# The output bias and the remaining expert weights are requested after the first two tiles' rows have been turned

### What does this kernel compute?

```python
x_flat = x.reshape(-1, Cc)
logits = jnp.einsum('tc,ec->te', x_flat, router_w)
probs = jax.nn.softmax(logits, axis=-1)
top_w, top_idx = jax.lax.top_k(probs, K)            # K = 2 of E = 8
top_w = top_w / (jnp.sum(top_w, axis=-1, keepdims=True) + 1e-09)
h = jax.nn.relu(jnp.einsum('tc,efc->tef', x_flat, w1) + b1[None])
y = jnp.einsum('tef,ecf->tec', h, w2) + b2[None]
sel = jnp.take_along_axis(y, top_idx[:, :, None], axis=1)
out = jnp.einsum('tkc,tk->tc', sel, top_w)
```

### What does the change do?

SyncE waits for the turns of tiles 0 and 1 (`t_done` at 2) before it requests the output bias `b2`, the weights of experts 5 to 7, and, behind them in its order, the first two raw pieces. The wait stands in both layers; `b2` and the raw pieces exist in layer 0 alone. The bias `b1` is requested as before.

```diff
@@ -1335,6 +1335,8 @@
 
             if layer == 0:
                 sp.dma_start(b1[:], a["b1"]).then_inc(w_kept[0], 16)
+            sp.wait_ge(t_done, 2)
+            if layer == 0:
                 sp.dma_start(b2[:], a["b2"].partition_broadcast(P)).then_inc(w_kept[1], 16)
             for e in range(AHEAD, E):
                 bring_home(sp, g, layer, e)
```

### What did one profiled run look like?

One profiled execution on the slowest core, in us unless ns is written; L12 is line 12 of the kernel. 1 busy time (PEld: TensorE's weight loads), 2 busy tenths in 40 slices (PEclk: granted clock), 3 DMA queues, 4 the chain that ended last, 5 costly groups with the idle time before them and its releaser, 6 DMA issues. The chain is left out here.

```text
span 1672.9 us, 36937 instructions
## 1 busy us (share of the span) xinstructions
PE 1475.3 (88%) x12752; PEld 1098.7 (66%) x12752; DVE 1025.3 (61%) x1887; ACT 837.3 (50%) x1583; POOL 668.4 (40%) x495
## 2 busy tenths in 40 slices
PE   6799798898898569999999996999978579999996
PEld 2424334334227559989889984777768469988885
DVE  5666676667667844555554444888858834444543
ACT  2675766766654425556664541667644422222221
POOL 3500402304200015554444443777750036565554
PEclk8899899899895579999999997999985789999998
DMA  5411321313216454567885434100006263355553
GB/s 171 164 51 51 125 75 50 125 50 106 71 51 226 151 213 106 143 163 223 236 233 127 102 65 122 34 25 26 27 1 224 91 205 65 61 138 134 142 133 70
DMA packets 110607, 191.53 MB, mean 114 GB/s; under 512 B 10928, under 2 KB 68580, under 8 KB 110180
## 3 DMA queue, kind: packets, MB, share of 16 engines
q1 hardware_dynamic: 80407, 149.44, 26.6%
q0 software_dynamic: 27264, 37.24, 12.8%
q10 hardware_dynamic: 2791, 2.84, 0.6%
HBM read 122.53 MB, written 66.96 MB: 113 GB/s over the span
## 5 line engine op out<-in xcount | busy, mean ns | idle before, releaser
L1426 PE MATMUL e_ph<-e_zTt,weights_a 128*128 128x256 f16 x2688 | 306.1, 275 | 0.1
L1426 PEld LDWEIGHTS e_ph<-e_zTt,weights_a 128*128 x2688 | 264.9, 99 | 32.7 <-issue 0.4
L1368 POOL DMA_INDIRECT e_zt<-token_parts,slot_token x142 | 146.7, 1033 | 209.7 <-issue 201.7
L1481 ACT ACTIVATE e_h<-e_ph,e_b 128x256 f32<-128x256 f32 (+1 forms) x344 | 128.3, 436 | 154.7 <-PE e_ph L1426 154.3
L1378 POOL DMA_INDIRECT token_rows<-e_ysb,slot_token x71 | 123.2, 1735 | 184.7 <-DVE e_ysb L1554 141.4
L1440 PE MATMUL e_pyt<-weights_b,e_hh 128*128 x1136 | 194.2, 273 | 2.5 <-issue 1.1
L703 ACT ACTIVATE probs<-lower_banks,shift 128x1024 f32<-128x1024 f32 x128 | 137.7, 1112 | 72.9 <-PE lower_banks L577 72.9
L760 DVE TENSOR_TENSOR acc<-acc,probs 128x1024 f32<-128x1024 f32 (+1 forms) x112 | 136.9, 1222 | 52.0 <-ACT probs L703 50.2
L1536 DVE TENSOR_TENSOR e_hl<-e_h,e_hh 128x512 f16<-128x512 f32 x142 | 94.4, 690 | 110.8 <-ACT e_hh L1492 110.6
L1378 POOL DMA_INDIRECT out_dram<-e_ysb,slot_token x71 | 113.1, 1592 | 113.7 <-DVE e_ysb L1557 76.8
L1440 PE MATMUL e_pyt<-weights_b,e_hl 128*128 x568 | 154.8, 273 | 0.0
(11 more groups left out here) (250 smaller groups left out, 2970.8 us busy)
## 6 DMA issues: line engine op xcount, KB each, us to landing
x_sb<-weight_parts SPq DMA_DIRECT2D x30, 1024.0 KB, 7.2
weight_parts<-w_split SPq DMA_DIRECT2D x32, 512.0 KB, 3.3
weights_a<-weight_parts SPq DMA_DIRECT2D x16, 1024.0 KB, 7.4
x_sb<-in_u SPq DMA_DIRECT2D x24, 512.0 KB, 5.3
weight_parts<-x_sb SPq DMA_DIRECT2D x24, 512.0 KB
w_raw<-in_w1T SPq DMA_DIRECT2D x16, 512.0 KB, 4.6
w_raw<-in_w2T SPq DMA_DIRECT2D x16, 512.0 KB, 4.6
weights_b<-weight_parts SPq DMA_DIRECT2D x8, 1024.0 KB, 9.6
```

Source lines behind the costliest of these rows:

```text
L1368: pool.indirect_dma_start(zt[:, i % 2, c, :], None, g.zrows, at).then_inc(ld[i % 2], 16)
L1426: last = pe.matmul(out[:, f, :], weights_up(i, e, wp, k, per[i] * q + f), zTs[:, s, 2 * zp + k, 0:cols[i] * P], start=(n == 0), stop=(n == 5))
L1481: last = act.activation(parted(hidden(h32, n), i)[:, f, :], parted(ph[:, bank_of(i, q)], i)[:, f, :], ACT.Relu, bias=b1[:, bass.ds(e, 1), ...
```

### What were the times without the change?

| | |
|---|---|
| time, median of 3 runs (lowest to highest) | 1678.0 us (1672.16 to 1683.27) |
| the profiled execution's own time; its span | 1674.64 us; 1672.9 us |
| mean granted TensorE clock, share of full speed | 0.923 |
| TensorE busy; VectorE; ScalarE; GpSimd | 88%; 61%; 50%; 40% |
| TensorE busy, 598 to 612 us (layer 0's experts start) | 3.64 us of 14.00 |
| TensorE busy, 624 to 640 us | 16.00 us of 16.00 |
| TensorE busy, 1340 to 1352 us (layer 1's experts start) | 2.43 us of 12.00 |
| TensorE busy, 1365 to 1380 us | 15.00 us of 15.00 |
| DMA busy share, 598 to 612 us; 1352 to 1365 us | 0.76; 0.93 |

### What was expected?

TensorE was taken to bound both expert stages once the first tile's products begin. About 3.8 us in layer 0 and 0.3 to 0.8 in layer 1 sum to some 4.3 us: predicted 1674 us, range 1667 to 1681.

### What happened to the run time?

About level: a run takes 0.4% less time than it did.

| | before | after |
|---|---|---|
| time, median of 11 runs | 1678.0 us (1670.92 to 1683.27) | 1669.79 us (1666.11 to 1675.89) |
| ratio to before | | 0.996, 95% interval 0.9943 to 0.9978 |
| profiled execution, its span | 1672.9 us | 1673.5 us |

The account below looks back on a forecast made before the run.

Parts of the forecast that it names:

- The gathers of layer 0: Start of layer 0: with the bulk held back, tile 1's turn starts near 605.5 us, products near 606.4, about 3.8 us won.
- Layer 1: Start of layer 1: fourth gather's issue to products takes 4.5 us; gathers already land in 3.1 to 4.0, so 0.3 to 0.8 won.
- TensorE passes the gain on: Both expert stages: TensorE bounds them once the first tile's products begin, so time given back before moves the whole stage forward.
- ScalarE's late raw piece, the way to the other side: Layer 0: ScalarE finds its first piece some 6 us late; passed whole to TensorE, 1680 us; most expected to vanish.

### Why was the prediction right, and which term it missed?

The prediction was a gain of about 4.3 us, 1674 us, with 1667 to 1681 as its range. Measured: 1669.79 us against 1678.0, ratio 0.996 with an interval of 0.9943 to 0.9978, so 3.7 to 9.6 us. The range held the unchanged 1678 too, so that the time fell into it says little of the mechanism; the stretches say more. The main cause is what the prediction named: in layer 0 the output bias and expert 5's weights, 3 MB, ran beside the gathers of the first two tiles and made TensorE's first product late; held back, they don't. With the wait in layer 0 alone the ratio was 0.9973 (0.9948 to 0.9999); in layer 1 alone 0.9994 (0.9975 to 1.0013).

- **The gathers of layer 0: about 3.8 us forecast, 3.88 measured.** From the end of the slot weights' copy, the last work ahead of the experts, to the first product it took 13.17 us before and 9.29 after. In three kernels that hold all of the bulk back it is 9.15 to 9.29, in two that don't 12.83 and 13.17. The bias alone beside the gathers made it 10.75, 2 MB of weights alone 12.62: the weights are the larger part. The forecast took 2.7 to 2.9 us as the time of a gather without bulk beside it, from a stretch of layer 1 in which ten 1 MB weight requests ran as well and the slowest gather took 4.3 us, so its rows didn't show what it read from them. The size held all the same: with the bulk held back, tile 1's turn began 2.68 to 2.82 us behind the issue of its last gather, 6.70 before. The Trainium skill, "DMA: Bandwidth & Descriptors", section "Queues, rings and completion order", says that each DMA engine takes turns between its queues, packet by packet. The trace agrees in so far as the gathers, a queue of their own, landed by 607.25 and 609.39 us before the change while expert 5's weights, asked for by 599.04 us, were complete only near 610.61, when expert 6's were requested behind them; but it was not tested as a mechanism.
- **The clock behind the first product: missed, 1.4 us.** The prediction counted the earlier start only, and had no term for the clock. The first 96 products took 12.98 us before and 11.55 after, since TensorE ran 4.8 us of them at the lower of its two clock levels before and 1.8 us after. In all eight kernels traced they took 10.6 us and half of the time that they ran at the lower level. Counted from the slot weights' copy, the clock fell at 0.9 us in all eight; it was up again at 17.9 us in the two with all 3 MB beside the gathers, at 14.6 with the bias or 2 MB of weights alone, and at 11.1 or 11.2 with 1 MB of weights or nothing. So a first product 3.9 us earlier came with a clock that rose 6.8 us earlier. But a late start doesn't always cost: with 2 MB of weights early it was at 12.62 us, and as the clock was up 1.9 us later the products took 11.59. Why the clock rose at one of these three moments isn't shown. This is the mis-sized term of the sum: layer 0's start gained 5.3 us (31.67 to 26.36 up to the first up product of tile 2), not 3.8. The Trainium skill, "TensorE: Matmul & The Clock Gate", section "Part 1: The HAM clock gate", says that the low clock is the default and activity releases it. The traces agree: granted 0.50 while TensorE waited for the gathers, and 1.00 from 7.8 us after its first transposes before the change, from 5.2 us after them with it.
- **Layer 1: 0.3 to 0.8 us forecast, about 0.5 measured in the mean, in another way and so by luck.** The first product came earlier by more than forecast: 9.02 to 9.16 us in the three kernels with the wait there, 9.94 to 11.35 in the five without. The clock took part of it back: it was up again at 13.8 to 13.9 us with the wait and at 12.9 to 14.0 without, no earlier for the earlier start, and the first 96 products needed 12.91 to 13.04 us with the wait and 11.41 to 12.61 without. Up to tile 2 the means are 24.96 and 25.46 us; in the kernels before and after alone it is 24.97 and 24.93, so the gain of layer 1 lies within the scatter of single traces.
- **TensorE passes the gain on: right.** It waited 3.9 us in 395 behind the start of layer 0 (3.3 before), for neither weights nor bias nor raw pieces. Tile 2 to the last product of the layer took 376.13 to 376.36 us with all the bulk held back and 375.86 and 375.97 without it: at most 0.5 us was given back.
- **ScalarE's late raw piece, the way to the other side: it happened and cost nothing that can be seen.** ScalarE waited 4.88 us for the first raw weight piece of layer 1 (6.08 with the wait in layer 0 alone), about the 6 us that were forecast, and TensorE's list of waits has none that follows from it.
- **The sum.** 5.3 us up to tile 2 in layer 0, less 0.4 behind it, and 0.5 in layer 1 are 5.4 us, or 0.32% of 1678, 4.9 without layer 1: inside the interval. The median moved by 8.2; single runs spread over 10 to 12 us, so the rest isn't told from noise.
- **Spans would have misled.** The profiled execution's span was 1672.9 us before and 1673.5 after. It reached the experts of layer 0 at 606.13 us in place of 597.05, 9.08 us late, ahead of the first changed instruction. Only intervals from one event to the next inside a stage show the change.

### What carries over to other kernels?

At the start of a stage, look for small gathers that the first product waits for, and for bulk that runs beside them: a large request whose first reader is tiles away can wait for a semaphore that the stage counts anyway, here even the first turn (9.17 us to the first product, as good as two turns). Before moving it, look for its readers: here one waited 5 us longer, on an engine with room. Where the effect is smaller than the spread between executions, time it from an event ahead of the change to one behind it, and carry on to where the clock is up again.

### What did the runs show of the hardware?

The cost of bulk beside the gathers isn't in proportion to its size: to a start of 9.2 us, 1 MB of weights added 0.8 us, 1 MB of broadcast bias 1.5, 2 MB of weights 3.4, and 3 MB of both 3.6 to 4.0 (two kernels with 3 MB, one run of each of the others). Beside 3 MB each of the four gathers took 6.9 to 7.0 us to land. And an earlier start changes how much work meets the low clock, either way: it saved 1.4 us in layer 0, where the clock rose 6.8 us earlier, and cost 0.8 in layer 1, where it rose no earlier (means of 12.2 and 13.0 us for the first 96 products, without and with the wait).
